# Routing and the next block's opening inside a feed-forward stage, weight folding in the last routing

### Which function is being tuned?

```python
x = x + tanh(g_xattn[0]) * decayed_sum(layernorm(x), ctx)        # q * sum over time of 0.9^gap * ctx*ctx
x = x + tanh(g_ffn[0])   * moe16_top2_and_shared(layernorm(x))   # silu(gate) * up, 16 experts + shared
x = x + tanh(g_xattn[1]) * attention16(layernorm(x), ctx)        # 16 heads of 8
x = x + tanh(g_ffn[1])   * moe8_top2(layernorm(x))               # per expert: norm(relu(norm(relu(xW1))W2))
x = x + tanh(g_xattn[2]) * attention16_masked(layernorm(x), ctx)
x = x + tanh(g_ffn[2])   * moe4_lora_top2(layernorm(x))
x = x + tanh(g_xattn[3]) * perceiver(ctx, layernorm(x))
x = x + tanh(g_ffn[3])   * transformer_block_with_moe8(layernorm(x))
```

### What was edited?

- `prepare` only loads, opens block 0 and computes its keys, values and one bias. The context is loaded before the rows, the l0 weights right after the first attention's weights, and the weights to be folded later in one piece.
- `route1` is gone. Its parts are methods of a class `Routing1`, with small tiles of its own. For blocks 0 to 2 they are played inside `ffn0` of the next block, at fixed steps (`extras`), all through PSUM bank 3. So is the preparation of that block's own keys and values. Opening the block after it (`open_rows`) enters at steps 14 to 20 of `ffn0`.
- The key blocks for the first attention are made by ACT, one head at each of steps 11 to 18.
- Each method waits for the one before it: `take` for `turn`, `logits` for `take`, `choose` for `logits`, `rank` for `choose`, `find_slots` for `rank`, `scatter` for `find_slots`, `take_comb` for `turn_comb`, `bias` for `take_comb`, `add_bias` for `bias`.
- After the last attention of phase a, `last_routing` routes block 3, prepares the context of phase c, and does the folding that stood in `prepare`.
- In `experts1` the turn of group g+2 stands after the third tile of group g, the copy of it ahead of the fourth relu, and the gathers of block 0 one group later. Its first ups wait for `folded` and for the normed context.

The diff, cut to the parts that carry this:

```diff
...
+            def logits(self, pe):
+                pe.wait_ge(weights_loaded, 16 * WEIGHTS)
+                pe.wait_ge(self.taken, self.value())
...
+            def find_slots(self, dve, link):
...
+                dve.wait_ge(self.ranked, self.value())
...
+                dve.tensor_copy(token_slots[:, 2 * TILES * i:2 * TILES * i + 2 * TILES], slots_of_tokens)\
+                    .then_inc(self.slots_ready, 1)
+
+            def scatter(self, pool, n):
+                if n == 0:
+                    pool.wait_ge(self.slots_ready, self.value())
+                at = 2 * TILES * self.i + n
+                pool.indirect_dma_start(x1_dram, bass.IndirectOffsetOnAxis(ap=token_slots[:, at:at + 1], axis=0),
+                                        xn[:, n // 2, :], None,
+                                        bounds_check=CHUNKS1 * P - 1).then_inc(scattered[n // TILES], 16)
...
+                    sp.wait_ge(flow_a.opened, due(flow_a.opened, 1))
+                    if more:
+                        load_rows(sp, i + 1)
+                    sp.wait_ge(context_a.turned, due(context_a.turned, 1))
+                    if more:
+                        load_context(sp, context_a, i + 1)
+                    else:
+                        load_context(sp, context_c, 0)
+                        load_masks(sp, 0)
+                        for name, dst in (("b2", b2), ("wi", wi), ("lora_a", lora_a)):
+                            sp.dma_start(dst, args[name]).then_inc(fold_loaded, 16)
...
+                    def extras(s):
+                        if routing is not None:
+                            if s == 3:
+                                routing.turn(pe)
+                            if s == 4:
+                                routing.logits(pe)
+                            if s == 6:
+                                routing.rank(pe)
+                            if s == 8:
+                                pe.wait_ge(routing.slots_ready, routing.value())
+                                context_a.turn(pe, banks[3])
+                            if s == 9:
+                                context_a.keys(pe, banks[3])
+                            if s in (10, 12):
+                                pe.wait_ge(kv1.k_ready, due(kv1.k_ready, 1))
+                                if s == 12:
+                                    pe.wait_ge(kv1.v_ready, due(kv1.v_ready, 2))
+                                kv1.values(pe, (s - 10) // 2, banks[3])
+                            if s == 14:
+                                pe.wait_ge(kv1.v_ready, due(kv1.v_ready, TILES))
+                                routing.turn_comb(pe)
+                            if s == 15:
+                                routing.bias(pe)
+                            if s == 17:
+                                pe.wait_ge(routing.route_done, routing.value())
+                        if s == 17 and more:
+                            sum_over_time(pe, banks[3])
...
+                    def extras(s):
+                        if routing is not None:
+                            if s == 4:
+                                routing.take(act)
+                            if s == 7:
+                                routing.halve(act)
+                            if s == 9:
+                                context_a.take(act, banks[3])
+                            if s == 10:
+                                kv1.take_keys(act, banks[3])
+                            if s == 15:
+                                routing.take_comb(act)
+                        if 11 <= s <= 18:
+                            key_block_by_act(act, kv1, s - 11)
...
+                        if routing is not None and 9 <= s <= 16:
+                            routing.scatter(pool, s - 9)
+                        if s == 12:
+                            give_root(pool, 2)
+                        if more and s == 13:
+                            square_context(pool)
+                        if more and s == 14:
+                            give_root(pool, 4)
+                        if more and s == 19:
+                            give_root(pool, 4)
+                        if s == 19:
...
+                    def extras(s):
+                        if routing is not None:
+                            if s in (4, 5):
+                                some(choice, 1)
+                            if s in (7, 8):
+                                some(slots, 1)
+                            if s == 9:
+                                routing.weigh(dve, link)
+                            if s == 10:
+                                for t in (0, 1):
+                                    kv1.place_values(dve, t, banks[3])
+                            if s in (11, 15):
+                                some(state, 1)
+                            if s == 13:
+                                for t in (2, 3):
+                                    kv1.place_values(dve, t, banks[3])
+                            if s == 16:
+                                routing.add_bias(dve)
+                        if s == 14:
+                            some(opening, 3)
+                        if s == 15:
+                            some(opening, 1)
+                        if s == 18:
+                            some(opening, 2)
+                        if s == 19:
+                            some(opening, 3)
+                        if s == 20:
+                            run(opening)
...
-                        if s == 6 and i > 0:
-                            dve.wait_ge(scattered, due(scattered, 0))
-                        if s in KEYS_BEHIND:
-                            dve.wait_ge(kv1.k_ready, due(kv1.k_ready, 1))
-                            kv1.key_blocks(dve, KEYS_BEHIND.index(s))
...
+                    routing.turn(pe)
+                    context_c.turn(pe, banks[3])
+                    routing.logits(pe)
+                    context_c.keys(pe, banks[3])
+                    bias_products(0)
+                    routing.rank(pe)
+                    bias_products(1)
...
+                        later_values(pe, half)
+                    routing.turn_comb(pe)
+                    pe.wait_ge(routing.combT_ready, routing.value())
+                    routing.bias(pe)
+                    column_sums(0)
+                    turn_normed_context(pe)
+                    pe.wait_ge(bias_taken, 1)
+                    column_sums(1)
+                    pe.matmul(banks[1][:, 0:D], k_a3["bv"].to_broadcast([P, P]), k_a3["wo"],
+                              start=True, stop=True).then_inc(products, 1)
+                    pe.wait_ge(lora_loaded, 16)
+                    for e in range(4):
+                        if e == 2:
+                            pe.wait_ge(folded, 1)
+                        m = pe.matmul(lora_banks[e][:, :], lora_a[:, e, :], lora_b[:, e, :], start=True, stop=True)
+                    m.then_inc(products, 1)
...
+                    routing.take(act)
+                    context_c.take(act, banks[3])
+                    kv2.take_keys(act, banks[3])
+                    for half in range(2):
+                        if half == 1:
+                            routing.halve(act)
...
+                        ins.then_inc(scaled_done, 1)
+                    routing.take_comb(act)
+                    key_blocks_by_act(act)
+                    take_normed_context(act)
...
+                    opening = open_context(dve, link)
+                    some(opening, 3)
+                    run(routing.choose(dve, link))
+                    some(opening, 1)
+                    run(routing.find_slots(dve, link))
+                    run(routing.keep_state(dve, link))
+                    routing.weigh(dve, link)
+                    dve.wait_ge(fold_loaded, 16 * 3)
...
+                    run(opening)
+                    routing.add_bias(dve)
+                    dve.wait_ge(products, 3)
+                    take_mean(0)
+                    dve.wait_ge(products, 5)
+                    dve.tensor_tensor(bo3[:, :], banks[1][:, 0:D], k_a3["bo"], ALU.add)
+                    take_mean(1).then_inc(folded, 1)
...
+                    pe.wait_ge(folded, 1)
+                    pe.wait_ge(context_c.taken, ahead(context_c.taken, 2))
...
                         for t in range(TILES):
                             up(g + 1, t)
                             down(g, t, numbers[t])
+                            if t == 2:
+                                turn(g + 2)
                         sum_squares(g)
-                        turn(g + 2)
...
-                        relus(g + 1)
+                        relus(g + 1, (0, 1, 2))
                         take_rows(g + 2)
+                        relus(g + 1, (3,))
...
-                        if g == 4:
+                        if g == 5:
                             for k in range(2):
                                 pool.wait_ge(y_stored[k], 16 * 2)
```

(25 more changed lines are left out.)

557 lines of the change are left out of this document (264 added, 293 removed).

### What does the profiler show before the change?

The page is one execution under the profiler, slowest core; times in us unless marked ns, Lnnn a source line. Parts: engine busy times, 40 slices in busy tenths (PEclk is TensorE's granted clock), DMA queues, the critical chain, the costliest instruction groups (busy, mean ns, idle before and its releaser), DMA issues.

```text
span 1386.1 us, 27108 instructions
## 1 busy us (share of the span) xinstructions
PE 1167.5 (84%) x10081; PEld 789.7 (57%) x10081; DVE 951.8 (69%) x2800; ACT 685.4 (49%) x1477; POOL 351.5 (25%) x301
## 2 busy tenths in 40 slices
PE   6885976868857995989889989889989889989887
PEld 4553644545537882546656546656546656546655
DVE  3466575485662767778686877686878686878684
ACT  3351341433525762566554567554557544567642
POOL 2113312314120151054210045220045130036100
PEclk9896995977968997999999999999999999999999
DMA  9201000000014550000000000010000010000000
GB/s 347 92 2 31 1 2 31 1 2 26 2 34 128 158 141 22 1 1 2 18 11 1 1 1 2 11 26 0 2 1 1 2 35 1 9 1 2 2 1 8
DMA packets 36160, 40.08 MB, mean 29 GB/s; under 512 B 5040, under 2 KB 27960, under 8 KB 35644
## 3 DMA queue, kind: packets, MB, share of 16 engines
q1 hardware_dynamic: 33984, 34.15, 8.0%
q0 software_dynamic: 2048, 4.21, 1.1%
HBM read 30.07 MB, written 8.28 MB: 28 GB/s over the span
## 4 chain that ended last, share of the span: by engine, by line
PE 47%; DVE 28%; issue 10%; ACT 6%; POOL 4%; DMA 2%; DVEq 0%; SPq 0%; POOLq 0%; ACTq 0%
PE bank L1762 4%; PE bank L1767 4%; PE bank L1554 4%; DVE work L669 3%; DVE small L668 3%; PE bank L947 3%; DVE small L675 3%; PE bank L2186 3%; PE bank L1755 2%; PE bank L2171 2%; PE bank L516 2%; PE bank L1798 2%; DVE small L2022 2%; PE bank L524 2%; PE bank L969 1%
## 5 line engine op out<-in xcount | busy, mean ns | idle before, releaser
L300 POOL TENSOR_TENSOR root<-variance,minus_half 128x2 f32<-128x2 f32 (+1 forms) x68 | 53.8, 792 | 596.7 <-DVE variance L317 337.5
L1937 ACT ACTIVATE work<-work,small 128x128 f32<-128x128 f32 x256 | 78.3, 388 | 84.8 <-DVE small L2064 84.8
L1995 POOL TENSOR_TENSOR small<-small 128x16 f32<-128x16 f32 x32 | 92.9, 2904 | 106.7 <-DVE small L2023 105.1
L390 ACT COPY xnT<-bank 128x256 f32<-128x256 f32 x56 | 20.6, 370 | 135.7 <-PE bank L385 135.6
L2022 DVE TENSOR_REDUCE small<-work 128x16 f32<-128x1024 f32 x48 | 58.4, 1217 | 42.3 <-ACT work L1901 40.7
L1767 PEld LDWEIGHTS bank<-consts,work 128*128 128x128 f32 x576 | 64.3, 141 | 29.3 <-issue 16.8
L634 ACT ACTIVATE work<-work 128x512 f32<-128x512 f32 x96 | 60.2, 630 | 40.8 <-DVE work L669 37.8
L1767 PE MATMUL bank<-consts,work 128*128 128x128 f32 x576 | 74.8, 275 | 5.4 <-DVE work L2036 2.5
L668 DVE TENSOR_REDUCE small<-bank 128x8 f32<-128x512 f32 x96 | 65.6, 683 | 17.2 <-PE bank L524 16.2
L1022 POOL TENSOR_TENSOR work<-work,small 128x256 f32<-128x256 f32 x64 | 46.1, 721 | 121.6 <-ACT work L996 121.6
L1762 PE MATMUL bank<-w_x,cxT 128*128 128x512 f32 x128 | 62.0, 606 | 17.1 <-DVE work L2036 17.1
(11 more groups left out here) (333 smaller groups left out, 2911.4 us busy)
## 6 DMA issues: line engine op xcount, KB each, us to landing
work<-in_up_dram SPq DMA_DIRECT2D x39, 258.0 KB, 3.0
y<-work SPq DMA_DIRECT2D x9, 258.0 KB, 4.8
q_more<-x_sorted SPq DMA_DIRECT2D x9, 256.0 KB, 3.4
w_f<-in_f_dram SPq DMA_DIRECT2D x1, 2180.0 KB
w_l<-in_l_dram SPq DMA_DIRECT2D x1, 2088.5 KB, 10.4
work<-in_ctx_dram SPq DMA_DIRECT2D x8, 256.0 KB, 3.3
w_f1d<-in_f1d_dram SPq DMA_DIRECT2D x4, 512.0 KB, 6.8
w_x<-in_x_dram SPq DMA_DIRECT2D x1, 2048.0 KB
```

The costliest lines, as they stand in the source:

```text
L1937: ins = act.activation(s_sb[b % 2][:, c * P:(c + 1) * P], s_sb[b % 2][:, c * P:(c + 1) * P], ACT.Exp, bias=negmax[b % 2][:, c:c + 1])
L1995: pool.tensor_tensor(k_rs, k_ssq, half_power, ALU.pow).then_inc(k_rooted, 1)
```

### How fast was the old version?

| | |
|---|---|
| Median of 3 runs | 1388.58 us (1387.90 to 1388.83) |
| Profiled execution, its own time | 1388.09 us |
| Span of its profile | 1386.1 us |
| PE busy | 1167.5 us, 84% (10081 matmul records) |
| DVE busy | 951.8 us, 69% |
| ACT busy | 685.4 us, 49% |
| POOL busy | 351.5 us, 25% |
| Mean granted clock of PE | 0.935 of full speed |

### What happened to the run time?

Run time went down by 1.6%.

The changed kernel takes **1367.12 us** (median of four runs, 1363.11 to 1369.57), the kernel before 1388.24 beside it: ratio **0.9835**, 95% interval 0.9812 to 0.9857. Forecast: 1363, range 1340 to 1376.

A forecast was written before the change was run, and what follows sets the result against it. PE was taken to bound `ffn0`, small dependent steps `route1`. From 1388.58 us: -22.5 + 4 - 85.2 + 58.4 + 15.9 + 4.4 - 0.5 = -25.5, so 1363, range 1340 to 1376.

The forecast's parts named there:

- Start: In `prepare`, folding leaves and the context loads sooner; `ffn0` of block 0 starts near 21.1 us: -22.5, between -19 and -24.
- First `ffn0`: Block 0: key blocks move to ScalarE and the next block's opening enters at steps 14 to 20: +4 us, +1 to +7.
- Hand-overs and the merged stage: Blocks 1 to 3: `ffn0` starts 28.4 us earlier each, -85.2; routing and preparation inside it cost +58.4 at the high clock.
- the wait at step 8: Merged `ffn0`: the context's turn waits for `slots_ready`, PE idles from 14.2 to 17.8, 3.6 us, the dearest wait.
- PE's clock: Merged `ffn0`: idling at step 8 halves the clock through step 10 and the values, 5.3 us a block, +15.9.
- GpSimd and VectorE: Merged `ffn0`: their shared port lets VectorE's opening stretch some scatters, under 2 us a block more, left out of the sum.
- Last routing: Folding now stands before the experts: their first turn +5.6 us, first ups 1.2 faster; +4.4, between 0 and +12.
- a chain that ends on `folded`: Last routing: named as a sign that would prove the prediction wrong; folding ending the chain would cost 13 us of VectorE time.
- Experts: Experts' phase: row waits in the moved turn +1.8 us, moved gathers -2.9 and +0.6; -0.5, between -7 and +4.
- the clock that holds: Rival, merged `ffn0`: PE's clock stays high, the 15.9 us fall away and first steps gain: 1342 us; chance 0.25.
- The slow clock throughout: Rival: the clock stays at 1.2 GHz through the merged stage, 20 us a block, 60 in all: 1423; chance 0.06.
- the merge does nothing: Rival: each extra waits as long as in `route1`, 85.2 us in place of 58.4 + 15.9: 1374; chance 0.07.

The follow-up runs named there:

- `norm_first`: In the last routing of the changed kernel, PE turns the normed context ahead of the first column sums; 1369.74 us, ratio 0.985.
- experiment 3: Changed kernel with five matmuls of 512 columns into idle bank 7 ahead of the wait at step 14; 1366.25 us, ratio 0.9848.
- experiment 6: Changed kernel with the folding left out of the last routing, so the experts compute with unfolded weights; 1362.95 us, ratio 0.983.
- Experiment 7: The same run as `norm_first`: changed kernel with the normed context turned ahead of the first column sums in the last routing; 1369.74 us, ratio 0.985.
- experiment 4: Changed kernel without the 24 scatters of blocks 0 to 2 and the waits for them; 1361.81 us, ratio 0.9785.
- `early_turn`: Changed kernel with the context's turn in step 8 waiting for the first half of the slots, no longer for slots_ready; 1357.44 us, ratio 0.9772.
- `gathers_back`: Changed kernel with only the first block's gathers put back to groups 4 to 7; 1367.45 us, ratio 0.9824.

### Why was the prediction right, and where it was not?

- **Start**, -22.5: measured -21.2 (PE at 22.40; in other runs of this `prepare` 22.2 to 24.6). Right. First `ffn0`, +4: 70.5 against 65.2, +5.3.
- **Hand-overs and the merged stage.** Period forecast 90.0, measured 88.7 and 88.8. Of its steps, the wait at step 8 (3.6 forecast, 3.26 measured), the context's turn (17.8 and 17.35 after the up of step 3) and the values (25.8 and 25.2) fit.
- **PE's clock is the step that failed.** I had it fall behind step 8 in each block and cost 5.3 there, "+15.9". In the changed kernel's profile it fell there in no block; over nine profiles 3 times in 27. Where it did, it lasted about as long as I had charged (117 to 127 in `norm_first`), and the block took 4.0 more. With 5.33 us of idle time it fell 3 times in 3, at some 1.3 us each. The place where it did fall, in 16 blocks of 16, was step 14, which I had not named. In its place the merged stage had more of its own: with the clock held my period would have been 84.7 (90.0 - 5.3), and 88.7 came. From step 14 on it came later than forecast, by 1.8 us at the turned weights (they end at 37.5, not 35.75) and by 4.3 at the sum over time (48.5, not 44.2), from the 2.71 us wait that VectorE's stretched operations made, and in part from the clock falling behind that wait (1.5 us by experiment 3). Two errors of about 5 and 4 us a block stood against each other: that the sum fits better than its parts is luck. The Trainium skill (TensorE: Matmul & The Clock Gate, HAM oscillation) describes long waits that throttle the array between bursts of matmuls. At 5.33 us the runs agree; behind the 3.26 us at step 8 the clock held 24 times in 27.
- **GpSimd and VectorE**, left out as "under 2 us a block": the 2.21 us beside 0.80 shows 1.4 us of it, leaving out the scatters 2.9 in block 2 (partly in my sum, as GpSimd's pace in steps 11 to 14). I had VectorE stretch the scatters; what counted was VectorE being stretched, by a scatter and the square together, at the place where PE waited. So the size was right and the way was not. The Trainium skill (SBUF — State Buffer, Who interferes with whom) has one port pair that GpSimd shares with VectorE, held for a whole instruction by whichever of the two comes first when VectorE's operation uses it. That VectorE is stretched beside GpSimd agrees with it (0.60 us beside nothing at 160.36, 0.80 beside a scatter, 2.21 beside both); no run here shows the lock itself.
- **Last routing**, +4.4, made of +5.6 to the experts' first turn and -1.2 for faster first ups. Measured +7.4 to the turn, of which experiment 6 gives 6.0 to the folding. The 1.2 did not come: the clock was at 0.50 from 394 to 400 here too, and from the first turn to the second group's ups it took 11.1 us against 10.9. The chain was right (ScalarE's scalings and copy, SP's loads); missed was that ScalarE's copy then waits for PE, whose column sums (5.2 us, the clock at 0.50 from 380 to 383) stand ahead of the turn. The changed kernel's timeline:

```profile
378.37 5.00 ACT L862 ACTIVATE work<-work,consts 128x512 f32<-128x512 f32 x8
379.66 5.40 PE L1391 MATMUL bank<-w_f1d,ones 128*128 128x512 f32 x8
384.90 0.60 PE L789 MATMUL bank<-consts,work 128*128 128x128 f32 x4
...
385.54 0.78 ACT L794 ACTIVATE cxT<-bank,w_x 128x512 f32<-128x512 f32 x1 [2.17 <-PE bank L789]
388.12 1.44 SPq L1546 DMA_DIRECT2D work<-in_up_dram  x3
...
391.94 2.10 PE L1419 MATMUL bank<-work 4*128 4x512 f32 x4 [0.87 <-DVE w_f1d L1453]
```

Experiment 7 shows that this, too, hid a second chain nearly as long. "Wrong would be a chain that ends on `folded`": PE's last wait ahead of the experts' rows is one for the means (0.87 us at 391.94), and the wait for the rows behind it is 0.31, so both chains end together there.
- **Experts**, -0.5: measured 104.6 against 105.45, -0.9 from the first group on. Its parts were +1.8 for the turn (1.3 to 1.9 over five groups) and -2.3 for the gathers (some -1.3, not settled; a third of 9.3 is also 3.1, not the 2.9 of the sum). The waits for rows inside the groups, forecast as 1.0 to 1.6 us, came as 0.9 to 1.6.
- **Sum**: 1363 for the profiled execution, measured 1363.11. The median of the runs is 4 us above it, as a block of 92.8 in place of 88.7 would make it; only profiled runs show their blocks, so for the others this is argued, not shown.
- **Rivals**: the clock that holds (1342) was right about step 8 and wrong in the time: from step 14 on each block lost about 4 us that it had not. The slow clock throughout did not come: 0.95 over the stage. That the merge does nothing fell too: 28.4 a block were taken out and 24.6 paid (88.7 against 92.5).

### What carries over to other kernels?

When work is merged into a full stage through one bank and one in-order queue, ask of each wait which single read or load really frees it: the two waits that cost most here ended on a signal given later than needed, and on a load issued later than needed (6 to 10 us each, for a line or two). Cost idle time of the matmul engine by itself. Price the clock as a spread with a few microseconds per fall, and look for the fall along the whole stretch, not behind the longest single wait: here a wait of 2.71 us close behind another brought it every time, one of 3.26 us after steady work 3 times in 27. A filler meant to hold the clock must end before the wait does. When a change lands on its forecast, compare stage by stage all the same: here two errors stood against each other.

### What did the runs show that I had not expected?

- The same idle time of PE, 3.26 us at the same place in the program, left the clock at 1.00 in 24 cases and brought it down in 3, and the block then took 4 us more (92.8 against 88.7) or, in experiment 4, 6.7 more than its next. A shorter one, 2.71 us behind a wait of 0.69 and a burst of 0.44, was followed by a fall in 16 cases of 16; with the filler in its place (9 cases) there was none there.
- Removing a cost made the clock lose more: `early_turn` took 3.26 us of idle time out, and blocks 1 and 2 lost 8.5 and 10.2 us of clock against 6.8. Only with the next wait filled did the gain appear.
- A gather into SBUF on GpSimd took 1.1 us in the earlier trace rows and 1.02 to 1.13 in `gathers_back`; with the moved order the first gather of a pair took 2.03 to 2.06, the second 1.05 to 1.08 (changed kernel, 468.16, 478.33, 488.28). In `gathers_back` it is the root ahead of the gathers that takes 1.9 instead, in the three groups behind the first. Which of VectorE's operations stands beside it was not tried.
